# Selective-scan phases: split remainders on TensorE, four products per chunk on GpSimd, and a decay exponential in place in PSUM

## The chip, the cores and the metric

The kernel runs on one core of a Trainium2 chip. The metric is the device time of one execution in microseconds (us). The core's engines work through queues of their own, in program order, and wait for one another on semaphores: TensorE (PE), VectorE (DVE), ScalarE (ACT), GpSimd (POOL) and SyncE (SP), which issues the transfers. SBUF is the working memory, PSUM the memory into which TensorE writes.

## The reference, cut to what matters

Four layers run after one another: an axial attention, a two-way selective scan (Mamba) with group norm, a linear attention with an MLP, and a selective scan on four groups of channels. The change touches the second layer, whose scan runs once forward and once backward over 224 x 224 = 50,176 tokens:

```python
xc = jax.nn.silu(xprev * conv_w[:, 0] + xp * conv_w[:, 1] + conv_b)
...
dt = jax.nn.softplus(dt_r @ W_dt + b_dt)
A = -jnp.exp(A_log)
def step(h, inp):
    dt_t, B_t, C_t, x_t = inp
    dA = jnp.exp(dt_t[:, :, None] * A)
    h = dA * h + (dt_t * x_t)[:, :, None] * B_t[:, None, :]
    y = jnp.einsum('bds,bs->bd', h, C_t)
    return (h, y)
...
y = jnp.moveaxis(ys, 0, 1) + D * xc
y = y * jax.nn.silu(z)
return y @ W_out
```

There are 256 inner channels with 16 states each.

## The kernel before, in words

`mamba_phase` is called for the kinds "forward", "backward" and "chunked" (the last layer). Each call walks over 98 chunks of 512 tokens. A chunk has 32 units; a unit is a tile of 128 partitions (channel and state) by 512 tokens. For each unit u:

- TensorE replicates the step sizes of u into a PSUM bank of `psD` (`replicate`, L791) and dt times x into `psX` (`replicate_x`, L799). Both are bf16 matmuls of the same 0/1 matrix `lanes` with `stack`. There are two `psD` banks and four `psX` banks. In units that the plan lists under `twice`, the replica into `psX` is computed twice, with the same result.
- ScalarE makes the decays: `da = exp(decay * psD)` (L561).
- VectorE multiplies `psX` by B in place (`product`, L649) and runs the recurrence with `da` and that product (`scan`, L664, backward L661) into `hs`.
- GpSimd multiplies `hs` by C into `hc` (L442), and TensorE sums the states (`sum_states`, L812) into `psY`.

`stack` holds dt and dt times x of a chunk as three bf16 parts whose sum is the float32 value. For each of four tiles (two halves of the channels, dt and dt times x) the split goes: ScalarE copies the tile to bf16 (`part_hi`, L519), GpSimd subtracts that from the tile (`take_hi`, L420), ScalarE copies the remainder to bf16 (`part_mid`, L523), GpSimd subtracts again (`take_mid`, L429), with the last remainder rounded to bf16. After the second tile of a half, SyncE issues 12 transfers that lay the parts into `stack` (`stack_up`, L350).

Each engine's program is written as 32 slots per chunk. In slot u VectorE has product u and scan u - 1; TensorE has the psX replica of u and the psD replica of u + 2; ScalarE has exponential u + 2. `SCHEDULES` says in which slot the steps that prepare the next chunk stand: the convolution and SiLU (conv), the step sizes with their softplus of six ScalarE operations (step0 and step1), the gates, the selection of B and C, the parts of the split, and the output projection. A number of 32 or more means the slot less 32 in the chunk itself. In a slot ScalarE runs its preparing steps ahead of its exponential, and TensorE starts with its psX replica, which may start when the scan of u - 4 has ended. A psD replica waits until the bank two steps back has been emptied by ScalarE.

## Time and profile before

| | us |
|---|---|
| median of three runs | 25,265.36 |
| range of these | 25,254.54 to 25,265.38 |
| profiled execution | 25,290.78 |
| its span | 25,288.9 |
| span of the forward scans, first to last start | 6,113.5 to 11,965.2 |
| span of the backward scans, first to last start | 12,031.3 to 18,048.1 |
| span of the chunked scans, first to last start | 18,879.7 to 25,276.3 |

The profile gives busy time per engine and per group of instructions, and the idle time ahead of an instruction with what ended it. VectorE is busy 90% of the whole span, PE 82%, GpSimd 81% and ScalarE 62%; the first quarter belongs to the attention and has other limits, so shares are to be read within a phase. PEclk is the granted TensorE clock as a share of full speed.

### The profile page before, as it was taken

The numbers are of one execution on the slowest core, as the hardware profiler recorded it, in microseconds if no ns is written. First come the engines' busy times: TensorE is split into PE (matmuls) and PEld (weight loads), VectorE is DVE, ScalarE is ACT, GpSimd is POOL, SyncE is SP. The second block draws the span as 40 slices with busy tenths as digits, with TensorE's granted clock in tenths as the row PEclk, the third lists the DMA queues.
The fourth block names the chain that finished last, engine by engine and source line by source line (L and its number), as shares of the span: only waits on it lengthen the run. The fifth ranks groups of instructions, "written<-read, shape, count | busy, mean of one in ns | idle before, by whom it ended". The sixth has DMA issues, their size and how long they took to land. (4 is left out here: it accounts for less than half of the span.)

```text
span 25288.9 us, 434296 instructions
## 1 busy us (share of the span) xinstructions
PE 20695.5 (82%) x97134; PEld 7732.7 (31%) x97134; DVE 22687.6 (90%) x27363; ACT 15629.2 (62%) x24791; POOL 20517.5 (81%) x18978
## 2 busy tenths in 40 slices
PE   7887788888888888887888888888778888888887
PEld 4444444443222222222222222222342222222222
DVE  7777777778999999999999999999869999999999
ACT  4554454523666666666666666666666666666666
POOL 5555555524999999998999999999748888888888
PEclk9998888899999999998888888888889999999999
DMA  5565788742111111111111111111241111111111
GB/s 84 85 87 81 78 80 80 76 95 75 35 36 36 36 35 36 36 36 35 39 39 39 39 39 39 40 38 39 81 152 33 33 33 33 33 32 33 33 33 31
DMA packets 1444661, 1295.88 MB, mean 51 GB/s; under 512 B 638384, under 2 KB 1060528, under 8 KB 1443312
## 3 DMA queue, kind: packets, MB, share of 16 engines
q1 hardware_dynamic: 1436384, 1259.61, 25.9%
q0 software_dynamic: 7056, 25.69, 0.2%
q14 instruction: 1151, 9.43, 0.1%
q8 instruction: 70, 1.15, 0.0%
HBM read 303.02 MB, written 206.05 MB: 20 GB/s over the span
## 5 line engine op out<-in xcount | busy, mean ns | idle before, releaser
L442 POOL TENSOR_TENSOR chunked_hc<-chunked_hs,chunked_cc 128x512 f32<-128x512 f32 x3136 | 3935.3, 1274 | 586.0 <-PE chunked_psY L812 302.6
L442 POOL TENSOR_TENSOR backward_hc<-backward_hs,backward_cc 128x512 f32<-128x512 f32 x3136 | 3943.4, 1275 | 279.0 <-DVE backward_hs L661 254.7
L442 POOL TENSOR_TENSOR forward_hc<-forward_hs,forward_cc 128x512 f32<-128x512 f32 x3136 | 3926.6, 1273 | 178.0 <-DVE forward_hs L664 150.8
L664 DVE TENSOR_TENSOR_SCAN chunked_hs<-chunked_da,chunked_hs,chunked_psX 128x512 f32<-128x512 f32 x3136 | 3975.5, 1270 | 0.0
L661 DVE TENSOR_TENSOR_SCAN backward_hs<-backward_da,backward_hs,backward_psX 128x512 f32<-128x512 f32 x3136 | 3974.4, 1270 | 0.0
L664 DVE TENSOR_TENSOR_SCAN forward_hs<-forward_da,forward_hs,forward_psX 128x512 f32<-128x512 f32 x3136 | 3972.4, 1269 | 1.3
L561 ACT ACTIVATE backward_da<-backward_psD,backward_decay 128x512 f32<-128x512 f32 x3136 | 2079.2, 684 | 1142.0 <-PE backward_psD L791 1049.8
L561 ACT ACTIVATE forward_da<-forward_psD,forward_decay 128x512 f32<-128x512 f32 x3136 | 2078.3, 684 | 968.6 <-PE forward_psD L791 901.1
L649 DVE TENSOR_TENSOR chunked_psX<-chunked_bb,chunked_psX 128x512 f32<-128x512 f32 x3136 | 2120.4, 679 | 601.6 <-PE chunked_psX L799 576.5
L561 ACT ACTIVATE chunked_da<-chunked_psD,chunked_decay 128x512 f32<-128x512 f32 x3136 | 2068.0, 683 | 892.0 <-PE chunked_psD L791 740.2
L649 DVE TENSOR_TENSOR backward_psX<-backward_bb,backward_psX 128x512 f32<-128x512 f32 x3136 | 2111.4, 676 | 186.5 <-PE backward_psX L799 169.9
L649 DVE TENSOR_TENSOR forward_psX<-forward_bb,forward_psX 128x512 f32<-128x512 f32 x3136 | 2108.1, 675 | 180.4 <-PE forward_psX L799 173.4
L1121 POOL TENSOR_TENSOR av_both<-av_pt 112x224 f32<-112x224 f32 x1792 | 1185.0, 688 | 1084.3 <-PE av_psO L1393 707.1
L1121 POOL TENSOR_TENSOR ah_both<-ah_pt 112x224 f32<-112x224 f32 x1792 | 1190.5, 690 | 1041.9 <-PE ah_psO L1393 771.4
L799 PE MATMUL forward_psX<-forward_stack,forward_lanes 96*128 96x512 bf16 x4704 | 1656.5, 408 | 390.1 <-DVE forward_hs L664 384.0
L799 PE MATMUL backward_psX<-backward_stack,backward_lanes 96*128 96x512 bf16 x4704 | 1722.1, 423 | 307.1 <-DVE backward_hs L661 301.0
L791 PE MATMUL chunked_psD<-chunked_stack,chunked_lanes 96*128 96x512 bf16 x3136 | 1258.1, 401 | 800.8 <-ACT chunked_da L561 338.1
L791 PE MATMUL backward_psD<-backward_stack,backward_lanes 96*128 96x512 bf16 x3136 | 1332.1, 425 | 697.4 <-ACT backward_da L561 481.4
L791 PE MATMUL forward_psD<-forward_stack,forward_lanes 96*128 96x512 bf16 x3136 | 1293.6, 413 | 671.6 <-ACT forward_da L561 431.6
L799 PE MATMUL chunked_psX<-chunked_stack,chunked_lanes 96*128 96x512 bf16 x4312 | 1505.2, 398 | 200.1 <-DVE chunked_hs L664 199.4
L1177 ACT ACTIVATE av_pt<-av_psT 112x448 f32<-112x448 f32 x1792 | 934.1, 541 | 1074.2 <-PE av_psT L1357 1070.1
L1177 ACT ACTIVATE ah_pt<-ah_psT 112x448 f32<-112x448 f32 x1792 | 934.1, 541 | 990.2 <-PE ah_psT L1357 985.6
(344 smaller groups left out, 44664.3 us busy)
## 6 DMA issues: line engine op xcount, KB each, us to landing
ah_st<-ah_parts SPq DMA_DIRECT2D x1344, 112.0 KB, 4.7
av_st<-av_parts SPq DMA_DIRECT2D x1344, 112.0 KB, 4.7
forward_stack<-forward_parts SPq DMA_DIRECT2D x2352, 64.0 KB, 2.0
backward_stack<-backward_parts SPq DMA_DIRECT2D x2352, 64.0 KB, 2.0
chunked_stack<-chunked_parts SPq DMA_DIRECT2D x2352, 64.0 KB, 2.0
le_hin<-h_att SPq DMA_DIRECT2D x28, 1120.0 KB, 5.8
le_vin<-v_att SPq DMA_DIRECT2D x28, 1120.0 KB, 5.7
forward_xin<-x SPq DMA_DIRECT2D x98, 257.0 KB, 2.8
```

The source lines that it names most:

```text
L442: eng.tensor_tensor(hc[:, u % SUMS, :], hs[:, u, :], cc[p][:, :], ALU.mult).then_inc(c_done, 1)
L561: eng.activation(da[:, v % DECAYS, :], psD[bank(f"rep{v}", m, p)][:, :], ACT.Exp, scale=decay[:, v:v + 1]).then_inc(drained, 1)
L649: eng.tensor_tensor(psX[u % XREPS][:, :], bb[p][:, :], psX[u % XREPS][:, :], ALU.mult).then_inc(product_done, 1)
L661: eng.tensor_tensor_scan(hs[:, u, ::-1], da[:, u % DECAYS, ::-1], source[:, ::-1], hs[:, u, 0:1], ALU.mult, ALU.add).then_inc(scan_done, 1)
L664: eng.tensor_tensor_scan(hs[:, u, :], da[:, u % DECAYS, :], source[:, :], hs[:, u, T - 1:T], ALU.mult, ALU.add).then_inc(scan_done, 1)
L791: eng.matmul(psD[bank(f"rep{v}", m, p)][:, :], lanes[:, s, :], stack[:, b, r, 0, :], start=True, stop=True).then_inc(filled, 1)
L799: mm = eng.matmul(psX[u % XREPS][:, :], lanes[:, s, :], stack[:, b, r, 1, :], start=True, stop=True)
L1121: eng.tensor_tensor(both[0:HALF, u % 11, :], pt[:, u, 0, :], pt[:, u, 1, :], ALU.add).then_inc(both_ready, 1)
L1177: eng.activation(pt[:, u, :, :], psT[u % 2][0:HALF, :, :], ACT.Exp).then_inc(p_ready, 1)
```

## The change

The forward and backward phases get a new `mamba_phase`; the chunked phase keeps the old text under the name `chunked_phase`.

- Remainders: `take_hi` and `take_mid` leave GpSimd. TensorE computes the tile minus its bf16 copy into the bank `psR`: identity times tile in float32, then minus identity (`negb`) times the bf16 part (`remainder`, in slot resa); after `part_mid` it adds minus identity times the middle part (`remainder_mid`, in slot resb). ScalarE reads both remainders from `psR` (`part_mid`, and the new `part_lo`). `psR` was the output projection's alone and is now taken in turns (`turn`).
- Shared units 4, 12, 16 and 27: their two replicas change places. Dt goes to `psX`, where ScalarE takes the exponential in place, as the first step of its slot (`exponential_x`). Dt times x goes to `psD`; ScalarE copies it to `xs`, and GpSimd multiplies it by B three slots ahead. The scan reads its decays from `psX` and its input from `xs`.
- The repeats (`twice`) go, and the slots of split and output are new. The parts have a buffer for each half; the transfers of a half now wait for the exponential of unit 26 (first half) or of unit 6 in the next chunk (second half) rather than for the last subtraction.

```diff
-        lost0=3, addlog0=4, addrelu0=5, scale0=7, takehi0=9, takehi1=11, takemid0=13, takemid1=15,
-        lost1=17, addlog1=18, addrelu1=20, scale1=22, takehi2=24, takehi3=26, takemid2=28, takemid3=30,
-        hi0=11, hi1=13, mid0=15, mid1=17, hi2=26, hi3=28, mid2=30, mid3=32,
-        ygate0=22, ygate1=6, out=13, result=14, twice=(4, 5, 7, 8, 9, 11, 12, 15, 17, 19, 21, 23, 25, 27, 29, 31)),
+        lost0=3, addlog0=4, addrelu0=5, scale0=7, lost1=17, addlog1=18, addrelu1=20, scale1=22,
+        hi0=10, resa0=15, mid0=16, resb0=18, lo0=19, hi1=13, resa1=20, mid1=21, resb1=23, lo1=24,
+        hi2=25, resa2=27, mid2=28, resb2=30, lo2=31, hi3=28, resa3=32, mid3=33, resb3=35, lo3=36,
+        stack0=24, stack1=36, ygate0=22, ygate1=6, out=10, result=11, shared=(4, 12, 16, 27)),
...
-                need(eng, lo_ready, 4 * m + 2 * b + 2)
+                    wait_drained(eng, f"rep{at_slot + LEAD}", chunk)
...
-            def take_hi(m, p, i):
-                b, q = i // 2, i % 2
-                need(eng, hi_ready, 4 * m + i + 1)
-                need(eng, mid_ready, 4 * m + i - 1)
-                eng.tensor_tensor(rest[:, q, :], steps_x[:, b, q, :], parts[:, 0, q, :],
-                                  ALU.subtract).then_inc(rest_ready, 1)
...
+                    if u + 3 in shared:
+                        v = u + 3
+                        wait_drained(eng, f"rep{v}", c)
+                        k = shared.index(v)
+                        eng.tensor_tensor(xs[:, k % 2, :], xs[:, k % 2, :], bb[p][:, :],
+                                          ALU.mult).then_inc(shared_done, 1)
                     need(eng, scan_done, c * UNITS + u + 1)
...
-                eng.activation(parts[:, 1, i % 2, :], rest[:, i % 2, :], ACT.Copy).then_inc(mid_ready, 1)
+                eng.activation(parts[:, i // 2, 1, i % 2, :], psR[:, :], ACT.Copy).then_inc(mid_ready, 1)
+
+            def part_lo(m, p, i):
+                need(eng, rest_filled, 4 * m + i + 1)
+                eng.activation(parts[:, i // 2, 2, i % 2, :], psR[:, :], ACT.Copy).then_inc(r_drained, 1)
...
+                if v in shared:
...
+                    eng.activation(xs[:, k % 2, :], source[:, :], ACT.Copy).then_inc(drained, 1)
...
+            def exponential_x(c, u):
+                need(eng, x_filled, c * UNITS + u + 1)
+                eng.activation(psX[u % XREPS][:, :], psX[u % XREPS][:, :], ACT.Exp,
+                               scale=decay[:, u:u + 1]).then_inc(xexp_done, 1)
...
                 for u in range(UNITS):
+                    if u in shared:
+                        exponential_x(c, u)
                     for step in due(steps, u + UNITS):
...
+                if u in shared:
+                    need(eng, xexp_done, shared_to(c, u))
+                    need(eng, shared_done, shared_to(c, u))
+                    decays, source = psX[u % XREPS][:, :], xs[:, shared.index(u) % 2, :]
...
-                    product(c, p, u)
+                    if u not in shared:
+                        product(c, p, u)
...
+            def remainder(m, p, i):
+                b, q = i // 2, i % 2
+                need(eng, hi_ready, 4 * m + i + 1)
+                need(eng, r_drained, turn(f"rest{i}", m))
+                eng.matmul(psR[:, :], W["eye"], steps_x[:, b, q, :], start=True, stop=False, skip_group_check=True)
+                eng.matmul(psR[:, :], negb[:, :], parts[:, b, 0, q, :], start=False, stop=True,
+                           skip_group_check=True).then_inc(r_filled, 1)
...
+            def remainder_mid(m, p, i):
+                need(eng, mid_ready, 4 * m + i + 1)
+                eng.matmul(psR[:, :], negb[:, :], parts[:, i // 2, 1, i % 2, :], start=False, stop=True,
+                           skip_group_check=True).then_inc(rest_filled, 1)
...
-                for _ in range(2 if u in plan["twice"] else 1):
-                    mm = eng.matmul(psX[u % XREPS][:, :], lanes[:, s, :], stack[:, b, r, 1, :], start=True, stop=True)
+                mm = eng.matmul(psX[u % XREPS][:, :], lanes[:, s, :],
+                                stack[:, b, r, int(u not in shared), :], start=True, stop=True)
```

ScalarE in slots 3 to 5 of a forward chunk before: the last operation of the first softplus (`lost`), then the exponentials of units 5, 6 and 7.

```order
L512 ACTIVATE forward_lost<-forward_lost 128x512
L80 REGISTER_ALU x2
L561 ACTIVATE forward_da<-forward_psD,forward_decay 128x512
L80 REGISTER_ALU x2
L561 ACTIVATE forward_da<-forward_psD,forward_decay 128x512
```

The same place after the change:

```order
L532 ACTIVATE forward_lost<-forward_lost 128x512
L80 REGISTER_ALU x2
L591 ACTIVATE forward_da<-forward_psD,forward_decay 128x512
L80 REGISTER_ALU
L596 ACTIVATE forward_psX<-forward_psX,forward_decay 128x512
L80 ISA
L547 ACTIVATE forward_parts<-forward_psR 128x512
L80 REGISTER_ALU x2
L591 ACTIVATE forward_da<-forward_psD,forward_decay 128x512
```

Between the exponentials of units 5 and 6 now stand the exponential in place for unit 4 and the last part of the split.

TensorE in slots 0 and 1 of a forward chunk before: the psX replica of unit 0, the first convolution (two taps), the replica of unit 1, the second convolution.

```order
L799 MATMUL forward_psX<-forward_stack,forward_lanes 128x512
L80 ISA x2
L740 MATMUL forward_psD<-forward_xin,forward_wconv 128x512 x2
L80 REGISTER_ALU
L799 MATMUL forward_psX<-forward_stack,forward_lanes 128x512
L80 REGISTER_ALU
L740 MATMUL forward_psD<-forward_xin,forward_wconv 128x512 x2
```

The same place after the change:

```order
L853 MATMUL forward_psX<-forward_stack,forward_lanes 128x512
L80 ISA x2
L828 MATMUL forward_psR<-forward_steps_x,forward_w 128x512
L829 MATMUL forward_psR<-forward_parts,forward_negb 128x512
L80 ISA x2
L783 MATMUL forward_psD<-forward_xin,forward_wconv 128x512 x2
L80 REGISTER_ALU
L853 MATMUL forward_psX<-forward_stack,forward_lanes 128x512
```

A remainder of the split, in float32 and bf16, now stands between the replica of unit 0 and the first convolution.

## Rows read from the trace of the kernel before

**Rows 1.** Stretches of forward and backward; columns: us, busy (instructions) per engine, PEclk, DMA.
```profile
7000.00:11000.00 4000.00, 3280.73 (x12055) 1033.23 (x12052) 3896.61 (x4419) 2771.43 (x4219) 3891.82 (x3215) 0.93 0.13 36
13000.00:17000.00 4000.00, 3341.35 (x11726) 1045.35 (x11722) 3884.34 (x4428) 2647.04 (x4037) 3798.21 (x3126) 0.89 0.14 39
```

**Rows 2.** Groups by line, VectorE, 7000 to 11000; busy us, mean ns, idle before.
```profile
L664 DVE TENSOR_TENSOR_SCAN forward_hs<-forward_da,forward_hs,forward_psX 128x512 f32<-128x512 f32 x2143 | 2714.5, 1269 | 0.9
```

**Rows 3.** Timeline, VectorE, from 9000; start, us, instruction [idle before <-releaser].
```profile
9000.10 0.67 DVE L649 TENSOR_TENSOR forward_psX<-forward_bb,forward_psX 128x512 f32<-128x512 f32 x1
9000.69 1.27 DVE L664 TENSOR_TENSOR_SCAN forward_hs<-forward_da,forward_hs,forward_psX 128x512 f32<-128x512 f32 x1
9001.87 0.67 DVE L649 TENSOR_TENSOR forward_psX<-forward_bb,forward_psX 128x512 f32<-128x512 f32 x1
```

**Rows 4.** Groups by line, GpSimd, 7000 to 11000.
```profile
L442 POOL TENSOR_TENSOR forward_hc<-forward_hs,forward_cc 128x512 f32<-128x512 f32 x2143 | 2682.5, 1273 | 108.2 <-DVE forward_hs L664 90.3 <-PE forward_psY L812 14.1 <-ACT forward_da L561 3.5
...
L420 POOL TENSOR_TENSOR forward_rest<-forward_steps_x,forward_parts 128x512 f32<-128x512 f32 x268 | 311.3, 1162 | 0.0
```

**Rows 5.** Timeline, VectorE: scan 4, product 6, a gate, product 7.
```profile
9049.17 1.27 DVE L664 TENSOR_TENSOR_SCAN forward_hs<-forward_da,forward_hs,forward_psX 128x512 f32<-128x512 f32 x1
9051.11 0.70 DVE L649 TENSOR_TENSOR forward_psX<-forward_bb,forward_psX 128x512 f32<-128x512 f32 x1 [0.67 <-PE forward_psX L799]
...
9053.17 0.69 DVE L628 TENSOR_TENSOR forward_yv<-forward_zs,forward_psY 128x512 f32<-128x512 f32 x1 [0.17 <-PE forward_psY L812]
9054.37 0.70 DVE L649 TENSOR_TENSOR forward_psX<-forward_bb,forward_psX 128x512 f32<-128x512 f32 x1 [0.52 <-PE forward_psX L799]
```

**Rows 6.** Timeline, ScalarE, same chunk: second SiLU, first step-size operation, exponentials 5 on.
```profile
9040.36 0.69 ACT L469 ACTIVATE forward_xc<-forward_psD,forward_w 128x512 f32<-128x512 f32 x1 [0.16 <-PE forward_psD L740]
...
9045.78 0.69 ACT L499 ACTIVATE forward_en<-forward_psD,forward_w 128x512 f32<-128x512 f32 x1 [1.49 <-PE forward_psD L769]
...
9049.32 2.06 ACT L561 ACTIVATE forward_da<-forward_psD,forward_decay 128x512 f32<-128x512 f32 x3
```

**Rows 7.** Timeline, TensorE, same chunk: replica 0, convolution, step sizes, replica after exponential 5.
```profile
9036.22 0.39 PE L799 MATMUL forward_psX<-forward_stack,forward_lanes 96*128 96x512 bf16 x1 [0.95 <-DVE forward_hs L664]
9036.45 1.93 PE L740 MATMUL forward_psD<-forward_xin,forward_wconv 128*128 128x512 f32 x4
...
9043.68 1.98 PE L769 MATMUL forward_psD<-forward_xc,forward_wdt 128*128 128x512 f32 x4
...
9050.04 0.61 PE L791 MATMUL forward_psD<-forward_stack,forward_lanes 96*128 96x512 bf16 x1 [2.12 <-ACT forward_da L561]
```

**Rows 8.** Stretches of 3 us, columns as in rows 1.
```profile
9048.00:9051.00 3.00, 0.96 (x2) 0.18 (x2) 2.44 (x3) 2.85 (x6) 3.00 (x4) 0.62 0.38 96
9051.00:9054.00 3.00, 3.00 (x12) 0.64 (x12) 2.57 (x3) 0.77 (x2) 1.92 (x2) 0.50 0.33 82
9054.00:9057.00 3.00, 3.00 (x10) 1.26 (x9) 2.63 (x4) 1.99 (x4) 3.00 (x4) 0.74 0.00 0
```

**Rows 9.** Groups by line, ScalarE, 7000 to 11000.
```profile
L561 ACT ACTIVATE forward_da<-forward_psD,forward_decay 128x512 f32<-128x512 f32 x2143 | 1420.2, 684 | 647.0 <-PE forward_psD L791 597.2 <-DVE forward_hs L664 41.4
...
L519 ACT ACTIVATE forward_parts<-forward_steps_x 128x512 bf16<-128x512 f32 x267 | 167.1, 626 | 79.3 <-POOL forward_steps_x L413 42.7 <-POOL forward_steps_x L407 34.7
```

**Rows 10.** Timeline: TensorE's replicas 21 (twice) and 22 with a state sum; VectorE's product 21.
```profile
9018.20 0.59 PE L799 MATMUL forward_psX<-forward_stack,forward_lanes 96*128 96x512 bf16 x2
...
9018.85 0.38 PE L799 MATMUL forward_psX<-forward_stack,forward_lanes 96*128 96x512 bf16 x1
9019.16 1.06 PE L812 MATMUL forward_psY<-forward_hc,forward_w 128*32 128x512 f32 x8
...
9019.57 0.67 DVE L649 TENSOR_TENSOR forward_psX<-forward_bb,forward_psX 128x512 f32<-128x512 f32 x1
```

**Rows 11.** SyncE's issues of one half of a stack: ns min/median/max, first and last start.
```profile
L350 SPq DMA_DIRECT2D forward_stack<-forward_parts x12: 517/591/599, 9076.1 to 9083.0; - x12
...
DMA to landing us min/median/max: 2.0/2.0/2.0
```

More of the change, by code:

```diff
@@ L103, in mamba_phase, with place, chunk_of @@
 def mamba_phase(nc, kind, x_dram, w_dram, out_dram, addend_dram=None, stats_dram=None):
+    layer3 = kind == "chunked"
+    rev = kind == "backward"
+    cols = MAMBA3_COLS if layer3 else MAMBA1_COLS
+    at, width = offsets(cols)
+    TAPS = 4 if layer3 else 2
+    HALO = TAPS - 1
+    SETUP = at["rep"][1]
+    plan = SCHEDULES[kind]
+    LEAD, DECAYS, SUMS, XREPS = 2, 8, 8, 4
+    def place(u):
+        return u // 16, u % 4, u // 4 % 4
+    def chunk_of(m, v):
+        return (m, v) if v < UNITS else (m + 1, v - UNITS)
@@ new lines, in mamba_phase, with products_to, shared_to, replicas @@
+    shared = plan["shared"]
+    own = UNITS - len(shared)
+    def products_to(c, u):
+        return own * c + sum(1 for v in range(u + 1) if v not in shared)
+    def shared_to(c, u):
+        return len(shared) * c + sum(1 for v in shared if v <= u)
+    held = plan["held"]
+    def replicas(u):
+        if u in held:
+            return []
+        first = u
+        while first - 1 in held:
+            first -= 1
+        return [LEAD + v for v in range(first, u + 1)]
+    names = [n for n in plan if n[:4] in ("conv", "gate", "bsel", "csel", "step", "var0")]
@@ new lines, in mamba_phase @@
+    queue, queue_last, queue_first = [], [], []
+    for u in range(UNITS):
+        due_now = [n for n in names if plan[n] == u]
+        queue += due_now + [f"rep{v}" for v in replicas(u)]
+        queue_first += due_now
+        queue_last += [f"rep{v}" for v in replicas(u) if v < UNITS]
+    spots = {n: i for i, n in enumerate(queue)}
+    spots_last = {n: i for i, n in enumerate(queue_last)}
+    spots_first = {n: i for i, n in enumerate(queue_first)}
+    PREPS, FULL = len(names), UNITS + len(names)
@@ new lines, in bank, with turn @@
+    def bank(name, m, p):
+        return spot(name, m if isinstance(m, int) else 2 + p) % 2
+    users = {"out": 2 * UNITS + plan["out"], **{f"rest{i}": plan[f"resa{i}"] for i in range(4)}}
+    if layer3:
+        users["center"] = plan["center"]
+    starts = sorted((UNITS * (m - 1) + at_slot, name, m) for name, at_slot in users.items() for m in range(CHUNKS))
+    turns = {(name, m): k for k, (_, name, m) in enumerate(starts)}
+    def turn(name, m):
+        if isinstance(m, int):
+            return turns[name, m]
+        return len(users) * m + turns[name, 10] - 10 * len(users)
@@ L105, in mamba_phase, with chunked_phase @@
+def chunked_phase(nc, kind, x_dram, w_dram, out_dram, addend_dram=None, stats_dram=None):
     layer3 = kind == "chunked"
@@ L2202, in network_kernel @@
     mlp_phase(nc, x2, ut, w_global, x3)
-    mamba_phase(nc, "chunked", x3, w_chunked, out)
+    chunked_phase(nc, "chunked", x3, w_chunked, out)
 def _pack(cols, parts):
```

582 lines of the change are left out of this document (575 added, 7 removed).

## Prediction

> **What bounds the kernel now.** I read the stretches by engine first, then the groups by line, then the timeline of one chunk. Only the forward and the backward phase change. In 4000 us of each, VectorE and GpSimd are both busy over 94%, ScalarE 66 to 69% [rows 1]. The forward stretch holds 2143 scans of 32 to a chunk [rows 2], so 67.0 chunks of 59.7 us. Durations overlap on VectorE, so cost is read from starts: a product is followed by its scan 0.59 us later, and a scan by the next product 1.18 us later [rows 3]. A chunk's 32 pairs of 1.77 us and two gates of 0.59 make 57.8 us; the other 1.9 us are pauses. GpSimd's 32 products by C, 8 step-size operations and 8 subtractions of 1.16 to 1.27 us [rows 4] fill the chunk as well. So two engines are full, and neither alone says what a saving is worth; that is read from the pauses.
>
> The largest pauses stand together in slots 5 to 7: 0.67, 0.17 and 0.52 us, 1.36 in all [rows 5]. ScalarE makes them. In slots 0 to 3 it loads two tables, does two SiLU and then the six operations of the step sizes (9045.78 to 9049.32, 3.54 us) before exponential 5 [rows 6]. TensorE then waits 2.12 us for that exponential to empty a psD bank, and the x replica of unit 6 stands behind it in TensorE's queue [rows 7]. Meanwhile the granted clock falls [rows 8].
>
> **The change, part by part.**
>
> *VectorE.* Four of 32 products leave: 4 x 0.59 = 2.36 us per chunk. The four scans of shared units read decays from PSUM and products from SBUF, the other way round; each still has one of either, so I take 1.18 us as now [rows 3]. Bounds: 0.05 us either way, 0.2 per chunk.
>
> *GpSimd.* Eight subtractions of 1.16 us go, four products of 1.27 come [rows 4]: 9.3 - 5.1 = 4.2 us fewer of 58.1 (3,892 over 67.0 chunks). It falls to 53.9, under VectorE's new 55.5. A product for unit v stands in slot v - 3 ahead of `hc` of v - 3 and waits for ScalarE's copy of slot v - 2; behind it queue the `hc` that TensorE sums. Cover: a slot leaves GpSimd 0.5 us, and the scan that needs the product comes three pairs (5.3 us) later. Cost taken: nothing; 1 us of DVE pause per shared unit if GpSimd is three operations behind.
>
> *ScalarE.* Four copies from PSUM replace four exponentials; four exponentials in place and four `part_lo` copies are new: 8 x 0.6 to 0.69 us = 5.1 us on some 41 (2,771 over 67.0). An exponential from PSUM into PSUM is not in the trace. Nearest rows: 0.63 (copy) and 0.68 (exponential into SBUF) [rows 9]; I take 0.69.
>
> *TensorE.* Sixteen repeats of the x replica go: two stand in 0.59 us where one takes 0.38 [rows 10], 0.21 each, 3.4 us. Each remainder adds one full-precision matmul (two conv matmuls take 1.93 us [rows 7], about 0.9 each) and two bf16: 1.3 us, 5.3 per chunk.
>
> *SyncE.* The stack's first half now waits for exponential 26 in slot 24, where before it waited for the last subtraction, slot 15. Its 12 issues of 0.59 us and 2.0 to land [rows 11], with 0.04 between issues, take 8.9 us; it is needed in slot 30. Six slots are 10.6 us, less some 2 us of ScalarE's own work ahead of that exponential: 0.3 us late. TensorE idled 0.95 us before the x replica of slot 0 [rows 7], which hides it. If that cover is gone, each us late is a us per chunk. Range 0 to 0.5.
>
> *What is late next.* I follow slots 0 to 4, counting from x replica 0 at 9036.22 [rows 7].
> 1. Now SiLU 1 waits 0.16 us for the second convolution [rows 6]: TensorE leads this chain. The remainder `resa3` is put ahead of the first convolution: 0.9 + 0.2 = 1.1 us later. `resb3` ahead of the step sizes: 0.2.
> 2. The step sizes reach ScalarE at 9.56 now (9045.78), so at 10.9. They take 3.54: 14.4. Exponential 5: 15.0. The new exponential in place for unit 4: 15.7.
> 3. Scan 4 needs that result. It now starts at 12.95 (9049.17 [rows 5]); without product 4 it could start at 12.36. So VectorE pauses 3.3 us.
> 4. The old pauses of 1.36 us come later in the same chain. Product 7 would be reached at about 19.0, and its replica was there at 18.15 even with the slow clock [rows 5]; they vanish.
>
> So 3.3 - 1.36 = 1.94 of the 2.36 us are given back; 0.42 us per chunk stay. The second burst, slots 16 to 20, goes the same way: the exponential for unit 16 and `mid0` run while TensorE still does the step sizes, so they cost nothing; replica 21 is ready 0.78 us ahead of product 21 now [rows 10], +0.21 without its repeat, -0.59 for product 16: 0.4 us left. Two phases of 98 chunks: 196 x 0.42 = 82 us. I take the same for the backward phase, whose chunk has the same burst and two more VectorE operations that change only in slot.
>
> **Skill against trace.** After 3 us with TensorE busy for 0.96, the granted clock was 0.50 in the next 3 us [rows 8]. The Trainium skill's page "TensorE: Matmul & The Clock Gate", section "What's actually happening", says that throttled is the default and that activity releases it, which speaks against taking 16 repeats out; the trace agrees in that place. By the rows of the sum the repeats are work saved; by that rule they held the clock, and the second rival below would follow.
>
> **The rivals.**
>
> *Full saving.* ScalarE's burst is not what ends last in slot 4, and all 2.36 us arrive: 196 x 2.36 = 463 us, 24,803. For it: GpSimd no longer delays ScalarE, and both full engines get lighter. Against it: item 1, SiLU 1 waits for TensorE, to which the change adds work.
>
> *The clock (slower).* Between slots 11 and 13 TensorE keeps two bf16 matmuls a slot, 0.42 us in 1.77, a smaller share than the 0.96 in 3 after which the clock fell. The fall lasted through 9051 to 9054 (0.50) and half of 9054 to 9057 (0.74) [rows 8], about 4.5 us. Starting slots 14 to 16 so, with a state sum (1.1 [rows 10]), a remainder (1.1), step sizes (1.98 [rows 7]) and six bf16 (1.3), TensorE does 2.25 us less work in that time. The second burst has 0.4 us of cover, so 1.85 us per chunk are lost. It decides where it happens in over 23% of the chunks (0.42 / 1.85). At two thirds of them: 25,183 + 196 x 0.667 x 1.85 = 25,425. Against it: `out` moves to slot 10, and its work plus the late start after slot 4 may fill these slots.
>
> *All of it eaten.* The chain of slots 0 to 4 is 0.4 us longer than counted (the stack late by 0.5 is enough): 25,265, no change.
>
> That the change does not do what it says can be left out: the order shows the four products gone from VectorE.
>
> **How the numbers follow.** The profiled execution took 25,290.8 us (span 25,288.9), 25.4 over the median of 25,265.4. 25,290.8 - 82 = 25,208.6 there; against the median 25,183. Chances: forecast 0.46, full saving 0.17, clock 0.22, eaten 0.15. A measurement of this kernel tells 0.2%, 50 us, from no change. The forecast is 82 us down with 0.4 us per chunk of unknowns (the bounds above), so 0.36 of its 0.46 lie beyond 50 us, 0.08 within, 0.02 on the other side; with the full saving that is 0.53 for faster. Same: 0.08 + 0.12 = 0.20. Slower: 0.22 + 0.03 + 0.02 = 0.27. The range runs from 24,880, which takes in part of the full saving, to 25,430, the clock at two thirds of the chunks; about 0.2 is left out.
>
> **What would show it.** Right: in slots 4 to 5 of a forward chunk VectorE waits some 3 us before the scan of unit 4, released by ScalarE's exponential into psX, and the waits of products 6 and 7 for TensorE are gone; GpSimd's share falls to about 91%. The clock: granted shares of 0.5 in slots 13 to 17 and pauses before products 20 to 22. The full saving: a forward chunk near 57.4 us and no wait over 1 us at scan 4. Wrong in the part on SyncE: TensorE waits in slot 30 longer than 1 us for the stack. What I weigh least surely is whether the burst's start moves by the 1.1 us of `resa3`.

## The result: 2% slower, and the profile after

The changed kernel took 25,764.72 us (median of four runs, 25,751.74 to 25,785.29), beside 25,259.95 for the kernel before: ratio 1.0202, 95% interval 1.0184 to 1.0220. The prediction was 25,183, faster. The profiled execution's span is 25,750.1 us against 25,288.9, so 461 us more.

First, where they are. The first and last starts of the scans, by phase, give 6,079.0 us for forward (before 5,851.7), 6,139.2 for backward (6,016.8) and 6,520.3 for chunked (6,396.6): 227, 122 and 124 us more; what lies between the phases gives back 12. The chunked phase is the surprise, since its text did not change. Its scans after, by source line (duration, then first and last start):

```profile
L1465 DVE TENSOR_TENSOR_SCAN chunked_hs<-chunked_da,chunked_hs,chunked_psX x3136: 1249/1270/1278, 19216.7 to 25737.1; 128x512 f32<-128x512 f32 x196
```

The stretches of [rows 1], after:

```profile
7000.00:11000.00 4000.00, 3209.25 (x11632) 1050.11 (x11630) 3623.72 (x4008) 2883.22 (x4588) 3514.00 (x2845) 0.95 0.13 35
13000.00:17000.00 4000.00, 3160.32 (x11471) 1019.96 (x11471) 3655.07 (x4080) 2808.35 (x4461) 3472.79 (x2805) 0.96 0.14 38
```

VectorE fell from 97% to 91% busy: it now waits. The granted clock rose, 0.93 to 0.95 and 0.89 to 0.96. Groups of VectorE in 7000 to 11000 (with [rows 2]), idle time last:

```profile
L709 DVE TENSOR_TENSOR_SCAN forward_hs<-forward_da,forward_hs,forward_psX 128x512 f32<-128x512 f32 x1809 | 2266.1, 1267 | 0.0
L687 DVE TENSOR_TENSOR forward_psX<-forward_bb,forward_psX 128x512 f32<-128x512 f32 x1810 | 1223.2, 678 | 230.2 <-PE forward_psX L853 208.5 <-issue 9.3 <-ACT forward_xc L486 3.4
L709 DVE TENSOR_TENSOR_SCAN forward_hs<-forward_psX,forward_hs,forward_xs 128x512 f32<-128x512 f32 x259 | 330.2, 1275 | 148.4 <-ACT forward_psX L596 148.4
```

The scan with its operands exchanged takes 1,275 ns, against 1,269 in [rows 2]. It is 1809 + 259 scans now against 2143, 61.9 us a chunk against 59.7. All of the second scan's idle time, 148.4 us in 64.6 chunks, is the wait for the exponential in place. One forward chunk, VectorE's products 2 and 5 and scan 4 (compare [rows 5]):

```profile
9162.60 0.70 DVE L687 TENSOR_TENSOR forward_psX<-forward_bb,forward_psX 128x512 f32<-128x512 f32 x1 [1.23 <-PE forward_psX L853]
...
9168.60 0.70 DVE L687 TENSOR_TENSOR forward_psX<-forward_bb,forward_psX 128x512 f32<-128x512 f32 x1 [0.95 <-PE forward_psX L853]
9171.58 1.28 DVE L709 TENSOR_TENSOR_SCAN forward_hs<-forward_psX,forward_hs,forward_xs 128x512 f32<-128x512 f32 x1 [2.28 <-ACT forward_psX L596]
```

The last two make 3.23 us where the prediction had 3.3. The first was not foreseen. ScalarE's first step-size operation, exponential 5 and the exponential in place, of the same chunk (compare [rows 6]):

```profile
9166.63 0.69 ACT L517 ACTIVATE forward_en<-forward_psD,forward_w 128x512 f32<-128x512 f32 x1 [1.65 <-PE forward_psD L812]
...
9170.17 0.67 ACT L591 ACTIVATE forward_da<-forward_psD,forward_decay 128x512 f32<-128x512 f32 x1
9170.74 0.65 ACT L596 ACTIVATE forward_psX<-forward_psX,forward_decay 128x512 f32<-128x512 f32 x1
```

What makes them late stands on TensorE, from slot 30 on (compare [rows 7]): psD replica 0, x replica 31, psD replica 1, x replica 0, the remainder of tile 3, the convolution.

```profile
9154.45 0.39 PE L846 MATMUL forward_psD<-forward_stack,forward_lanes 96*128 96x512 bf16 x1 [0.81 <-DMA forward_stack<-forward_parts]
9154.67 0.38 PE L853 MATMUL forward_psX<-forward_stack,forward_lanes 96*128 96x512 bf16 x1
9154.89 0.38 PE L846 MATMUL forward_psD<-forward_stack,forward_lanes 96*128 96x512 bf16 x1
9155.10 0.38 PE L853 MATMUL forward_psX<-forward_stack,forward_lanes 96*128 96x512 bf16 x1
9156.18 1.13 PE L828 MATMUL forward_psR<-forward_steps_x,forward_w 128*128 128x512 f32 x2 [0.70 <-ACT forward_parts L547]
9157.14 0.38 PE L829 MATMUL forward_psR<-forward_parts,forward_negb 128*128 128x512 bf16 x1
```

Three delays add up. TensorE waits 0.81 us for the stack. ScalarE, which waits for that replica, writes the last part of tile 2 late, so the bank `psR` is not free for tile 3: 0.70 us. Then the remainder runs, 1.2 us. The convolution began 0.23 us after x replica 0 before (9036.22 to 9036.45 in [rows 7]), and now 2.26 us after it (9157.36). In the waits by pair (sum, count, longest), the first two stand in nearly every chunk, the one for `psR` for two remainders of each (tiles 1 and 3):

```profile
PE forward_psR L828 <- ACT forward_parts L547: 118.2, 195, 4.1
...
PE forward_psD L846 <- DMA forward_stack<-forward_parts: 78.7, 96, 2.0
```

The same pair before:

```profile
PE forward_psD L791 <- DMA forward_stack<-forward_parts: 1.7, 1, 1.7
```

The second burst, in an even forward chunk: TensorE's remainder of tile 1 stands ahead of the gates, and both run mostly at the lower clock level (granted clock 0.66 in the mean of 9133 to 9138; four gate matmuls in 3.20 us; four of the convolution took 1.93 in [rows 7]).

```profile
9133.03 1.30 PE L828 MATMUL forward_psR<-forward_steps_x,forward_w 128*128 128x512 f32 x2 [0.56 <-ACT forward_parts L547]
9134.13 0.63 PE L829 MATMUL forward_psR<-forward_parts,forward_negb 128*128 128x512 bf16 x1
9134.55 3.20 PE L789 MATMUL forward_psD<-forward_xin,forward_w 128*128 128x512 f32 x4
```

VectorE's product 21 then waits:

```profile
9138.23 0.69 DVE L687 TENSOR_TENSOR forward_psX<-forward_bb,forward_psX 128x512 f32<-128x512 f32 x1 [1.71 <-PE forward_psX L853]
```

VectorE's pauses per forward chunk, mean over chunks 8 to 89 of the two traces:

| pause (us) | before | after |
|---|---|---|
| products 0, 1 (loop's edge) | 0.46 | 0.57 |
| products 2, 3 | 0 | 1.03 |
| product 5 and scan 4 | 0 | 3.23 |
| products 6, 7 and the gate between | 0.76 | 0 |
| product 21 | 0.30 | 0.96 |
| all | 1.52 | 5.90 |

4.38 us more of pauses less 2.36 of products are 2.0 of the 2.26 us by which the chunk grew; a pause also ends the overlap of neighbouring operations, which makes the rest.

### The profile page after: what moved, and what is told of

The parts are those of the page before. It is cut to its first block and busy times, and to the rows that moved or that the text cites. A ratio compares the mean times of both kernels' runs of the same rounds, so it can differ in the third digit from the quotient of the medians.

```text
span 25750.1 us, 436082 instructions
## 1 busy us (share of the span) xinstructions
PE 20698.9 (80%) x97134; PEld 7818.9 (30%) x97134; DVE 22254.3 (86%) x26581; ACT 16302.3 (63%) x26359; POOL 19785.5 (77%) x18194
## 3 DMA queue, kind: packets, MB, share of 16 engines
q8 instruction: 70, 1.15, 0.0%
## 5 line engine op out<-in xcount | busy, mean ns | idle before, releaser
L706 DVE TENSOR_TENSOR_SCAN backward_hs<-backward_da,backward_hs,backward_psX 128x512 f32<-128x512 f32 x2744 | 3447.1, 1268 | 0.4
L709 DVE TENSOR_TENSOR_SCAN forward_hs<-forward_da,forward_hs,forward_psX 128x512 f32<-128x512 f32 x2744 | 3437.3, 1267 | 0.0
L591 ACT ACTIVATE backward_da<-backward_psD,backward_decay 128x512 f32<-128x512 f32 x2744 | 1815.7, 687 | 851.1 <-PE backward_psD L846 716.6
L591 ACT ACTIVATE forward_da<-forward_psD,forward_decay 128x512 f32<-128x512 f32 x2744 | 1823.6, 688 | 725.9 <-PE forward_psD L846 585.0
L687 DVE TENSOR_TENSOR forward_psX<-forward_bb,forward_psX 128x512 f32<-128x512 f32 x2744 | 1854.8, 678 | 412.7 <-PE forward_psX L853 379.7
L687 DVE TENSOR_TENSOR backward_psX<-backward_bb,backward_psX 128x512 f32<-128x512 f32 x2744 | 1856.4, 678 | 336.8 <-PE backward_psX L853 302.8
L846 PE MATMUL backward_psD<-backward_stack,backward_lanes 96*128 96x512 bf16 x3136 | 1269.5, 405 | 858.8 <-ACT backward_da L591 443.2
L853 PE MATMUL backward_psX<-backward_stack,backward_lanes 96*128 96x512 bf16 x3136 | 1246.1, 397 | 323.6 <-DVE backward_hs L706 319.9
L853 PE MATMUL forward_psX<-forward_stack,forward_lanes 96*128 96x512 bf16 x3136 | 1255.6, 400 | 242.1 <-DVE forward_hs L709 241.5
```

What stands on the lines that cost most here:

```text
L591: eng.activation(da[:, v % DECAYS, :], source[:, :], ACT.Exp, scale=decay[:, v:v + 1]).then_inc(drained, 1)
L687: eng.tensor_tensor(psX[u % XREPS][:, :], bb[p][:, :], psX[u % XREPS][:, :], ALU.mult).then_inc(product_done, 1)
L706: eng.tensor_tensor_scan(hs[:, u, ::-1], decays_back, source_back, hs[:, u, 0:1], ALU.mult, ALU.add).then_inc(scan_done, 1)
L709: eng.tensor_tensor_scan(hs[:, u, :], decays, source, hs[:, u, T - 1:T], ALU.mult, ALU.add).then_inc(scan_done, 1)
L846: eng.matmul(psD[bank(f"rep{v}", m, p)][:, :], lanes[:, s, :], stack[:, b, r, int(v in shared), :], start=True, stop=True).then_inc(filled, 1)
L853: mm = eng.matmul(psX[u % XREPS][:, :], lanes[:, s, :], stack[:, b, r, int(u not in shared), :], start=True, stop=True)
```

## The experiments

The theories: **A**, place in the order: work in the slots where TensorE and ScalarE lead costs its full time, elsewhere little. **B**, the clock. **G**, **J** and **F** are named where they come up. All times are in the table that ends this section.

**Repeats.** The first run takes the repeats out of the kernel before, the second puts them back into the changed kernel (the replica loop runs twice again for units in `twice`).

```diff
-        ygate0=22, ygate1=6, out=13, result=14, twice=(4, 5, 7, 8, 9, 11, 12, 15, 17, 19, 21, 23, 25, 27, 29, 31)),
+        ygate0=22, ygate1=6, out=13, result=14, twice=()),
```

> The kernel before, with the repeated x replicas of the forward and backward phases taken out and nothing else. Theory A (order: the loss of the change comes from the remainders of tile 3 that stand ahead of the convolution and the step sizes on TensorE, and from the unit shared in slot 4): repeats are work off the path, 25,210 to 25,290 us, pauses of VectorE in slots 16 to 22 unchanged. Theory B (clock: repeats held TensorE's clock in the second burst): 100 us or more slower than the kernel before (25,360 and up), with a pause of over 1 us before product 20 or 21 in most chunks.

> The changed kernel with the repeated x replicas of the kernel before put back in its forward and backward phases. Theory A: more work for TensorE in the same order, 25,760 to 25,850 us. Theory B (the missing repeats let the clock fall and that is the loss): 100 us or more below the changed kernel, 25,665 or less, with a smaller share of half clock in slots 4, 5, 18 and 19.

Without them the kernel before is 0.18% faster (0.9982, interval 0.9973 to 0.9992), and forward is 48 us shorter. Backward stays as it was (2.5 us shorter): there product 21 waits 0.71 us per chunk in place of 0.11, where theory A had no change. Back in the changed kernel they gain 67 us, 61 of it in forward, less than theory B's 100 and against theory A's sign. In the forward phase the pauses before products 1 to 3 fall from 1.15 to 0.68 us per chunk, and slots 31 and 0 (a slot counted from one scan's start to the next, chunks 8 to 89), at half clock for 15% of their time in the changed kernel, show none. Whatever the repeats give, it is 67 of the 505 us and not the main cause.

**The two halves of the change.** No shared units:

```diff
-        stack0=24, stack1=36, ygate0=22, ygate1=6, out=10, result=11, shared=(4, 12, 16, 27)),
+        stack0=24, stack1=36, ygate0=22, ygate1=6, out=10, result=11, shared=()),
```

> The changed kernel with no shared units: the remainders on TensorE and the new slots alone. Theory A: the burst of slots 0 to 4 stays late, VectorE gets 4 x 0.59 us of products back, the 3.2 us of pauses at product 5 and scan 4 become some 1.5 us at products 5 and 6; the pause of 1.2 us before product 2 stays. So 0.6 us per chunk more than the changed kernel, 25,760 to 25,890 us, and about 500 to 630 over the kernel before: the loss belongs to the remainders. Rival C (the shared units are what costs): back at the kernel before or under it, 25,150 to 25,300.

Forward and backward are together 12,225 us, and 12,218 in the changed kernel: four products a chunk off VectorE gave nothing. Against the kernel before without repeats (11,818) the remainders alone cost 407 us. Rival C falls. The time is 146 us below theory A's range: 122 of this is the chunked phase, back at 6,399, and the 0.6 us per chunk that theory A gave the shared units did not come.

**Tile 3's remainder** out of the slots of the convolution, with shared units and without:

```diff
-        hi2=25, resa2=27, mid2=28, resb2=30, lo2=31, hi3=28, resa3=32, mid3=33, resb3=35, lo3=36,
-        stack0=24, stack1=36,
+        hi2=25, resa2=27, mid2=28, resb2=30, lo2=31, hi3=28, resa3=36, mid3=37, resb3=38, lo3=39,
+        stack0=24, stack1=39,
```

> The changed kernel with the fourth tile's remainder moved out of the slots of the convolution: resa3 from slot 0 to 4, mid3 1 to 5, resb3 3 to 6, lo3 and stack1 4 to 7. Theory A: the convolution, SiLU and step sizes come 1.3 us or more earlier, the pause before product 2 (1.23 us in odd, 0.6 in even chunks) goes, the pauses at product 5 and scan 4 fall from 3.2 to about 1.9 us; 2.0 to 2.3 us per chunk, 25,310 to 25,370 us. Theory B: pauses belong to the half clock in slots 4 and 20; less than 0.7 us per chunk is gained, 25,630 or more.

> The kernel with the fourth tile's remainder late, and no shared units. Theory A (what the remainders cost is their place in the burst of slots 0 to 3): forward and backward come near those of the kernel before without repeats, 25,220 to 25,330 us. Rival H (remainders cost on TensorE and ScalarE in other slots too): the move saves no more than it did with shared units, 218 us of the two phases, so about 25,395.

The move gains 218 us in the two phases with shared units and 286 without, so place decides. It gained half of theory A's 2.0 us per chunk: the pause before product 2 went, but product 5 and scan 4 still wait (2.88 us per forward chunk), because VectorE arrives earlier too. Without shared units 121 us stay over the kernel before without repeats, so theory A's range for that run was too low. Rival H's 25,395 us came out (25,387), and remainders cost in other slots too, though the two phases gained more than its 218.

**Unit 8 in place of unit 4**, with tile 3 late. Theory G: from scan 28 of one chunk to the exponential of unit 5 runs a chain of fixed length, and a product saved inside it turns into waiting.

```diff
-shared=(4, 12, 16, 27)
+shared=(8, 12, 16, 27)
```

> The kernel with the fourth tile's remainder late, and with unit 8 shared in place of unit 4. Theory G (from the end of one chunk to the exponential of unit 5 runs a chain of TensorE and ScalarE of fixed length; a product taken from VectorE inside it only becomes waiting time, and the exponential in place of unit 4 stands at its end): the 2.5 to 3.2 us of pauses at product 5 and scan 4 become one of some 1.1 us before product 6; 1.0 to 1.3 us per chunk, 25,280 to 25,345 us against 25,537. Rival (a shared unit is worth the same wherever it stands): 25,490 to 25,590.

> The kernel with the fourth tile's remainder late, and units 8, 14, 23 and 27 shared, none of them in the slots of the two chains. Theory G: against units 8, 12, 16 and 27 the 1.6 us pause at scan 12 in the forward phase (0.1 to 0.25 in the backward) goes and the second burst loses the exponential of unit 16: 25,210 to 25,290 us. Rival (GpSimd's backlog or ScalarE's slots move the same wait to another unit): 25,380 or more.

Forward and backward fell by 145 us: theory G's sign, at 0.74 us per chunk in place of 1.0 to 1.3. In the forward phase a new wait took the rest, scan 12 for GpSimd's product. The wait of line 709 for line 453, by source line (us, times):

```profile
  POOL forward_xs L453: 153.2, 94
```

GpSimd has its step-size operations and a late `hc` to make up there. With units 8, 14, 23 and 27 it went (forward 92 us shorter), but scan 27 now waits 0.85 us in both phases and scan 14 0.55 in forward, again mostly for GpSimd's product, and backward is 22 us longer. Of the 136 to 216 us expected 85 came: part of the wait moved to other units, as the rival had it.

**The first two tiles' remainders earlier:**

```diff
-        hi0=10, resa0=15, mid0=16, resb0=18, lo0=19, hi1=13, resa1=20, mid1=21, resb1=23, lo1=24,
+        hi0=10, resa0=12, mid0=13, resb0=14, lo0=15, hi1=13, resa1=18, mid1=19, resb1=22, lo1=23,
```

> The kernel with the fourth tile's remainder late, and the first two tiles' remainders out of slots 15 to 20 too: resa0 in slot 12, mid0 13, resb0 14, lo0 15, resa1 18, mid1 19, resb1 22, lo1 23. Theory A (place in the burst): the pauses before product 20 (0.6 to 1.0 us per chunk, forward alone) go, 25,440 to 25,480. Theory B (clock: the gates run at half clock there whatever stands ahead): 25,500 to 25,560.

Slower by 76 us than with tile 3 late alone, outside both ranges. The pauses moved: product 21 waits 0.49 in every chunk of both phases, product 19 some 0.6 to 0.8, and product 11 1.33 in even forward chunks. These slots are no freer than the old ones: the remainder of tile 0 now waits until the output projection has been read out of `psR`, in forward 108 us in all by ScalarE and in backward 260 by VectorE, waits that the run before does not have, and TensorE's waits for the middle parts doubled (forward, 203 us after 103):

```profile
PE backward_psR L828 <- DVE backward_yout L677: 260.4, 96, 2.7
PE forward_psR L834 <- ACT forward_parts L543: 203.0, 197, 1.3
...
PE forward_psR L828 <- ACT forward_yout L579: 108.2, 96, 1.1
```

**The stack's wait.** SyncE sends the first half after the exponential of unit 26. SyncE's issues (the first 8 of 12) and ScalarE's last part of tile 1, copy of B and exponential 26 in the changed kernel:

```profile
9145.45 4.95 SPq L377 DMA_DIRECT2D forward_stack<-forward_parts  x8
```

```profile
9142.61 0.59 ACT L547 ACTIVATE forward_parts<-forward_psR 128x512 bf16<-128x512 f32 x1
9144.25 0.60 ACT L505 ACTIVATE forward_bb<-forward_psD 128x512 f32<-128x512 f32 x1 [1.05 <-PE forward_psD L797]
9144.74 0.68 ACT L591 ACTIVATE forward_da<-forward_psD,forward_decay 128x512 f32<-128x512 f32 x1
```

The parts are there at 9143.2; the transfers wait 2.2 us longer, since the copy of B waits for TensorE ahead of that exponential. Theory J: this was not hidden.

```diff
-                if isinstance(chunk, int) and chunk < 0:
+                if b == 0 or isinstance(chunk, int) and chunk < 0:
                     need(eng, r_drained, turn(f"rest{2 * b + 1}", m) + 1)
```

> The changed kernel with one wait of SyncE different: the first half of the stack is sent when ScalarE has written the last part of tile 1, and no longer when it has done the exponential of unit 26. In the changed kernel's trace that exponential ends 2.2 us after the last part (9145.4 against 9143.2), the 12 transfers begin at 9145.45, and TensorE waits 0.81 us for them in slot 30. Theory J (the late stack was not hidden: it holds up replica 0, ScalarE's last part of tile 2 and with it the remainder of tile 3 ahead of the convolution): the wait in slot 30 goes, the convolution starts 0.8 to 1.2 us earlier after scan 28, forward and backward fall by 150 to 235 us together, 25,530 to 25,615 us. Rival (it was hidden, as the prediction had it): less than 50 us, 25,715 or more.

One wait of SyncE is worth 217 us (1.0114, interval 1.0097 to 1.0131, against 1.0202), and TensorE's waits for the stack are gone from the list. But the wait for `psR` stayed, 0.59 us ahead of tile 3 in odd forward chunks in place of 0.70:

```profile
PE forward_psR L828 <- ACT forward_parts L547: 116.0, 195, 4.1
```

Both ends of that wait moved: psD replica 0 came 0.88 us earlier and the convolution 0.87 (table below), which is theory J's chain. Of the 2.8 us by which the convolution came late the stack thus made 0.87; the rest is the remainder and a wait for `psR` that stands without the stack's delay too. Forward gained 75 us and backward 121: in forward, product 21 now waits 1.53 us in place of 0.96, with slot 19 at half clock for 82% of its time in place of 46%.

The chain in an odd forward chunk, us from the end of scan 28, mean over chunks 11 to 87:

| kernel | convolution | step sizes | scan 4 | scan 8 |
|---|---|---|---|---|
| before | 0.28 | 9.61 | 13.01 | 22.35 |
| changed | 3.09 | 12.37 | 17.31 | 25.00 |
| stack earlier | 2.22 | 11.49 | 16.44 | 24.12 |
| tile 3 late | 1.43 | 10.81 | 15.75 | 24.24 |
| tile 3 late, units 8 and 23, stack earlier | 0.30 | 9.64 | 12.89 | 21.04 |

**The chunked phase.** First, its weights without the new columns:

```diff
-              "fold": 128, "eye": 128}
-MAMBA1_COLS = MAMBA_COLS
+              "fold": 128}
+MAMBA1_COLS = MAMBA_COLS | {"eye": 128}
```

> The changed kernel with the 128 columns of the identity taken out of the chunked phase's weights again, so that this phase has the addresses, the code and the weights of the kernel before. Theory D (addresses or weight load): the chunked scans, first to last start, go from 6,520 us back to about 6,397, the whole to about 25,640. Rival E (the same code falls into another pattern of granted clock, by when it starts): the chunked scans stay off 6,397 by tens of us or more, and the time is within 60 us of 25,765.

It stayed at 6,528 us: theory D falls. In the traces of all kernels the phase has two lengths, 6,379 to 6,411 and 6,520 to 6,552, and they go with one thing: how long ScalarE takes from the branch at the end of its loop to its next record, 2.45 to 2.54 or 0.23 to 0.24 us. The kernel before, first operation after the branch (a pause that no other engine ends), then the same in the kernel before with ScalarE's loop moved by 147 copies:

```profile
20971.03 0.63 ACT L519 ACTIVATE chunked_parts<-chunked_steps_x 128x512 bf16<-128x512 f32 x1 [2.04 <-issue]
```

```profile
20998.97 0.62 ACT L523 ACTIVATE chunked_parts<-chunked_steps_x 128x512 bf16<-128x512 f32 x1
```

```diff
             eng.wait_ge(wconv_ready, 2)
+            if layer3:
+                for k in range(147):
+                    eng.activation(pad[:, k:k + 1], epst[:, :], ACT.Copy)
```

> The kernel before with 112 tiny copies of ScalarE (one element a lane, into a buffer that nothing reads) ahead of the chunked phase's first chunk: as many instructions as the changed forward and backward phases add to ScalarE's program. They cost up to 20 us once. Theory F (where ScalarE's program of the chunked phase lies decides how long the branch at the end of its loop takes, and so which pattern the phase falls into): the branch falls from 2.5 to 0.24 us and the chunked scans, first to last start, go from 6,397 to some 6,520 us; 25,350 to 25,400 in all, forward and backward as before. Rival (the pattern comes from the new phases themselves): 6,380 to 6,400, 25,245 to 25,275.

> The kernel before with 147 tiny copies of ScalarE ahead of the chunked phase's first chunk in place of 112: counted in the trace, ScalarE's loop of that phase then begins 148 instructions later than in the kernel before, as in the changed kernel (with 112 it was 113, with the remainders alone 81, and in both the branch took 2.46 us). Theory F: at this place the branch takes 0.24 us and the chunked scans take 6,520 us or more, 25,380 to 25,430 in all. Rival (what decides is in the new phases, not the place): branch 2.46 us, chunked scans 6,378 to 6,400, 25,250 to 25,290.

112 copies did nothing; 147 gave the short branch and 6,531 us in an otherwise untouched kernel (1.0058, interval 1.0041 to 1.0075). Theory F holds: the place of the loop in ScalarE's program decides. Counted in records with each loop once, the branch was slow with the loop beginning at 2,734 to 2,865 and quick at 2,880 to 2,885 and 3,816.

The quick branch makes the phase slower. Windows of 4 us around the chunk's start in the kernel before, columns as in [rows 1], from ScalarE's pause on:

```profile
20971.00:20975.00 4.00, 2.53 (x12) 0.65 (x13) 2.87 (x5) 3.75 (x7) 4.00 (x4) 1.00 0.02 8
20975.00:20979.00 4.00, 2.59 (x10) 0.63 (x9) 4.00 (x6) 3.37 (x7) 4.00 (x5) 1.00 0.00 0
20979.00:20983.00 4.00, 2.91 (x13) 1.04 (x14) 4.00 (x5) 2.39 (x5) 3.90 (x4) 1.00 0.00 0
```

The same place with the loop moved:

```profile
21001.00:21005.00 4.00, 3.26 (x15) 0.86 (x15) 3.17 (x5) 3.46 (x7) 4.00 (x4) 1.00 0.01 4
21005.00:21009.00 4.00, 1.64 (x6) 0.42 (x6) 4.00 (x6) 2.43 (x5) 4.00 (x5) 0.92 0.00 0
21009.00:21013.00 4.00, 3.15 (x11) 0.77 (x12) 4.00 (x5) 1.21 (x4) 4.00 (x4) 0.50 0.00 0
```

TensorE does its work earlier, then rests (1.64 of 4 us busy), and the granted clock is 0.50 in the next window, ahead of the convolution, whose first eight matmuls then take 4.66 us in place of 3.66. VectorE's longest pause in that chunk is 3.39 us against 2.22:

```profile
20993.47 0.70 DVE L649 TENSOR_TENSOR chunked_psX<-chunked_bb,chunked_psX 128x512 f32<-128x512 f32 x1 [2.22 <-PE chunked_psX L799]
```

```profile
21025.04 0.70 DVE L653 TENSOR_TENSOR chunked_psX<-chunked_bb,chunked_psX 128x512 f32<-128x512 f32 x1 [3.39 <-PE chunked_psX L803]
```

That the lower clock is what lengthens that pause is read from the windows, not tried alone. Moving the loop further, with units 8, 14, 23 and 27:

> The kernel with units 8, 14, 23 and 27 shared, with 936 tiny copies of ScalarE ahead of the chunked phase's first chunk, which put its loop between the places where the branch took 2.46 us, if these repeat every 256, 512 or 1,024 instructions. Theory F: branch near 2.5 us, chunked scans 6,380 to 6,410, less some 30 us for the copies: about 110 us below the kernel without the copies. Rival: branch 0.24 us, chunked scans 6,520 to 6,560, 30 us above it.

Branch 0.23 us: the places don't repeat every 256, 512 or 1,024 records. The 936 copies also cost 87 us in place of 30.

**Everything mended.** Fewer shared units (shorter programs for ScalarE), then the stack's wait as well:

```diff
-shared=(8, 14, 23, 27)
+shared=(8, 23)
```

> The kernel with the fourth tile's remainder late, and only units 8 and 23 shared: each shared unit adds some 17 instructions to ScalarE's program, so the loop of the chunked phase begins near 2,849, next to 2,848 where the branch took 2.46 us. Theory G: against units 8, 14, 23 and 27 VectorE has two products more (1.18 us), and the pauses at scans 27 (0.85) and 14 (0.5, forward alone) go: forward and backward some 11,800 us together, as there. Theory F: branch 2.46 us, chunked scans 6,380 to 6,410. Together 25,180 to 25,250 us, at or under the kernel before. Rival (what the new phases do decides the chunked pattern): branch 0.24 us, chunked scans 6,520 or more, 25,330 or more.

> The same with units 8, 14 and 23 shared: one product fewer on VectorE (0.59 us) against a pause of 0.3 to 0.5 us at scan 14, so forward and backward 11,740 to 11,800 us. The loop of the chunked phase begins near 2,866, between 2,848 (branch 2.46 us) and 2,880 (0.24): chunked scans 6,390 or 6,540 by theory F, 25,170 to 25,210 or 25,310 to 25,350, and branch and time must go together.

> The kernel with the fourth tile's remainder late and units 8 and 23 shared, with the same wait of SyncE. There the convolution starts 1.1 us later after scan 28 than in the kernel before, of which theory J makes the late stack the cause: forward and backward fall by 1.0 to 1.2 us per chunk, 25,189 - 196 x 1.1 = 24,970, 24,940 to 25,010 us, 1% under the kernel before. Rival (something else holds the convolution): 25,130 or more.

The first two have the long branch and a short chunked phase, and are under the kernel before. The third unit adds nothing: scan 14 waits 0.57 us in the forward phase for a product of 0.59. With the stack sent earlier the kernel takes 24,992.37 us, 0.9898 of the kernel before (interval 0.9881 to 0.9915); taking out the repeats alone gave 0.9982 of this. Its convolution starts where it did before the change, and its stretches are:

```profile
7000.00:11000.00 4000.00, 3321.55 (x12199) 1085.74 (x12404) 3919.05 (x4411) 2980.78 (x4753) 3579.87 (x2895) 0.97 0.14 37
13000.00:17000.00 4000.00, 3268.91 (x11812) 1058.50 (x12012) 3886.85 (x4406) 2859.03 (x4540) 3478.17 (x2804) 0.97 0.15 40
```

VectorE is full again (98 and 97%), with two products fewer.

Median; ratio to the kernel before in the same series with its 95% interval; scans from first to last start by phase; ScalarE's branch in the chunked phase (us):

| kernel | us | ratio | forward | backward | chunked | branch |
|---|---|---|---|---|---|---|
| before | 25,259.95 | 1 | 5,851.7 | 6,016.8 | 6,396.6 | 2.54 |
| changed | 25,764.72 | 1.0202 [1.0184, 1.0220] | 6,079.0 | 6,139.2 | 6,520.3 | 0.24 |
| before, no repeats | 25,203.51 | 0.9982 [0.9973, 0.9992] | 5,803.3 | 6,014.3 | 6,381.4 | 2.45 |
| changed, repeats back | 25,697.49 | 1.0169 [1.0152, 1.0186] | 6,017.8 | 6,137.7 | 6,529.5 | 0.24 |
| changed, no shared units | 25,613.58 | 1.0142 [1.0125, 1.0159] | 6,050.1 | 6,174.9 | 6,398.6 | 2.45 |
| tile 3 late | 25,537.21 | 1.0111 [1.0094, 1.0128] | 5,983.1 | 6,017.6 | 6,537.7 | 0.24 |
| tile 3 late, no shared | 25,386.63 | 1.0047 [1.0030, 1.0063] | 5,852.5 | 6,086.4 | 6,401.2 | 2.46 |
| tile 3 late, tiles 0, 1 earlier | 25,613.27 | 1.0132 [1.0115, 1.0149] | 6,003.1 | 6,052.9 | 6,548.8 | 0.24 |
| tile 3 late, 8, 12, 16, 27 | 25,426.39 | 1.0058 [1.0042, 1.0075] | 5,942.3 | 5,913.8 | 6,552.4 | 0.24 |
| tile 3 late, 8, 14, 23, 27 | 25,340.97 | 1.0029 [1.0019, 1.0039] | 5,850.6 | 5,936.1 | 6,544.4 | 0.24 |
| the same, 936 copies | 25,415.38 | 1.0058 [1.0041, 1.0075] | 5,830.3 | 5,936.2 | 6,531.5 | 0.23 |
| tile 3 late, 8, 14, 23 | 25,203.74 | 0.9981 [0.9972, 0.9990] | 5,846.1 | 5,957.2 | 6,383.0 | 2.45 |
| tile 3 late, 8, 23 | 25,188.99 | 0.9975 [0.9966, 0.9984] | 5,838.6 | 5,952.0 | 6,395.5 | 2.45 |
| changed, stack earlier | 25,547.25 | 1.0114 [1.0097, 1.0131] | 6,003.6 | 6,018.0 | 6,541.6 | 0.24 |
| tile 3 late, 8, 23, stack earlier | 24,992.37 | 0.9898 [0.9881, 0.9915] | 5,692.0 | 5,873.7 | 6,410.8 | 2.50 |
| changed, chunked weights as before | 25,794.31 | 1.0219 [1.0202, 1.0237] | 6,075.0 | 6,138.7 | 6,528.1 | 0.24 |
| before, 112 copies | 25,273.49 | 0.9998 [0.9988, 1.0008] | 5,851.7 | 6,016.8 | 6,378.7 | 2.46 |
| before, 147 copies | 25,417.40 | 1.0058 [1.0041, 1.0075] | 5,852.3 | 6,016.6 | 6,531.3 | 0.24 |

## Why the prediction was wrong, step by step

- **SyncE: "0.3 us late", hidden by TensorE's 0.95 us of idle time.** This step failed. TensorE waits 0.81 us, and what stands behind that replica is ScalarE and through it the bank of the next remainder. The idle time of [rows 7] stands on TensorE alone and covers nothing of this path: with the stack sent in time psD replica 0 comes 0.88 us earlier and the convolution 0.87. The idle time is gone besides: with the stack in time x replica 0 starts 0.06 us after scan 28 with none left, with the stack late 0.83 us after. With tile 3 late and no shared units the same wait, 0.80 us, was hidden as said: there the convolution starts 0.33 us after scan 28, and 0.28 in the kernel before. Which step of the shared units uses the idle time up is not shown. The cost is 217 us by its own run. The sign named for it, a wait over 1 us in slot 30, would have missed it.
- **Step 1, "1.1 us later".** Mis-sized: the convolution starts 2.0 us later after x replica 0, 0.70 of it a wait for `psR`, and 2.8 us later after scan 28. The remainder's own time, 1.2 us (said 1.1), was right; the wait for `psR` had no term.
- **Steps 2 and 3.** From x replica 0 the step sizes came at 11.5 us (said 10.9), exponential 5 began at 15.1 (14.4), the exponential in place at 15.6 (15.0) and scan 4 at 16.5 (15.7). VectorE waits 3.23 us (3.3): the wait is the one forecast, but that its size came out is luck. The chain was 0.8 us late, and VectorE came to it 0.9 us later than said: product 2 waits for an x replica that stands behind the delayed convolution. That pause of 1.03 us per chunk (products 2 and 3) had no term.
- **Step 4, "the old pauses of 1.36 us vanish".** They did, but they were that long in every second forward chunk alone (0.17 in the others); the mean was 0.76. One chunk was read as if it were all.
- **The second burst, "they cost nothing".** Product 21 waits 0.96 us per forward chunk, 0.66 more than before. The 0.4 us of cover left out the remainder of tile 1 ahead of the gates.
- **The sum.** -0.42 per forward chunk, with +1.03, +0.66, +0.60 and 0.11 at the loop's edge less 0.07 at scan 4, is +1.9; measured +2.0 in pauses and products. The backward chunk grew by 1.3 us and was taken to be alike.
- **"Only the forward and the backward phase change."** The chunked phase took 124 us more.
- **The rivals.** Full saving: against it spoke item 1, rightly. The clock, the rival that ended slower, did not decide: slots 11 to 16 stood at half clock for at most 11% of their time in the forward phase, and the repeats are worth 67 us. In slots 19 and 20, where the gates run, half clock took 46 and 30% of the time, but 49 and 27% before the change. Taking the repeats out of the kernel before hardly moved the mean granted clock, 0.912 against 0.910. By place it did: of slots 11 to 20, 2.4 instead of 1.4 stood at half clock in forward and 3.3 instead of 1.9 in backward; of slots 4 to 10, 3.1 instead of 2.6 in forward, but 1.8 instead of 4.7 in backward. The Trainium skill ("TensorE: Matmul & The Clock Gate", "What's actually happening") has it that activity releases the clock. The second burst agrees with this, the first burst of the backward phase does not.
- **GpSimd.** Its share fell to 88% (said 91), because chunks are longer, and no scan of the changed kernel's forward phase waited for its products, as forecast; at scan 12 with another set of units they cost 1.6 us, more than the 1 us named.

## What to carry to other kernels

Before work is put on an idle engine, follow the chain that restarts each chunk and put nothing ahead of it, no remainder, no shared unit and no transfer's wait; what is saved inside such a chain only becomes a pause. A moved wait has to be followed to its release, through everything that stands ahead of the releasing instruction on its engine. Pauses are averaged over several chunks, and a phase that was not touched is compared too.

## What the runs showed of the hardware

The branch at the end of a loop of ScalarE took 2.45 to 2.54 us or 0.23 to 0.24 us, for the same 336 records of loop, by where the loop begins: slow at 2,734 to 2,865, quick at 2,880 to 2,885 and at 3,816. The Trainium skill, "Runtime: NRT & Kernel Launch", section "Instruction fetch mechanics", says that a taken branch whose target is no longer in the engine's small instruction buffer has to wait for a fetch. The runs agree in so far as place decides, and show a price of 2.2 us; that the pause is a fetch is shown by none of them. And a pause that went away made its phase 124 to 135 us longer; the windows above show TensorE's work earlier and the clock lower after it.
